# A routed two-layer kernel: the operand splits of the next tile in a new order around slice 7

**Trace summary.** The page is one execution under the profiler, slowest core; times in us unless marked ns, Lnnn a source line. Parts: engine busy times, 40 slices in busy tenths (PEclk is TensorE's granted clock), DMA queues, the critical chain, the costliest instruction groups (busy, mean ns, idle before and its releaser), DMA issues.

```text
span 2694.2 us, 49749 instructions
## 1 busy us (share of the span) xinstructions
PE 2597.3 (96%) x16172; PEld 2348.1 (87%) x16172; DVE 1828.9 (68%) x2597; ACT 1390.6 (52%) x2355; POOL 340.8 (13%) x388
## 2 busy tenths in 40 slices
PE   6999999999999999999999999999999999999998
PEld 5888888888888889888889888889888889999897
DVE  5777787777777666777667777667777664555555
ACT  3555555545555555555555555555555553433443
POOL 3334343333433000000000000000000000000000
PEclk9999999999999999999999999999999999999999
DMA  6566666666666444444444444444444443433454
GB/s 223 206 218 212 221 235 204 210 201 219 220 211 208 160 147 141 145 142 139 141 146 140 150 137 140 142 149 138 153 134 139 144 136 122 125 120 120 138 177 136
DMA packets 219661, 443.65 MB, mean 165 GB/s; under 512 B 60752, under 2 KB 60880, under 8 KB 219472
## 3 DMA queue, kind: packets, MB, share of 16 engines
q1 hardware_dynamic: 201024, 375.51, 43.1%
q0 software_dynamic: 18432, 67.12, 7.2%
q10 hardware_dynamic: 144, 0.28, 0.0%
HBM read 375.70 MB, written 67.11 MB: 164 GB/s over the span
## 4 chain that ended last, share of the span: by engine, by line
PE 88%; DVE 7%; issue 2%; ACT 1%; DMA 1%; SPq 0%; DVEq 0%; ACTq 0%
PE y_ps L459 9%; PE y_ps L461 8%; PE y_ps L460 8%; PE o_ps L459 6%; PE o_ps L460 6%; PE o_ps L461 6%; PE up_ps L459 6%; PE up_ps L460 6%; PE up_ps L461 6%; PE gate_ps L459 5%; PE gate_ps L461 5%; PE gate_ps L460 5%; PE pair_ps L460 4%; PE pair_ps L461 4%; PE pair_ps L459 4%; DVE x_lo L896 2%
## 5 line engine op out<-in xcount | busy, mean ns | idle before, releaser
L896 DVE TENSOR_TENSOR w_lo<-w_raw,w_hi 128x1792 fp32r<-128x1792 f32 (+1 forms) x281 | 517.4, 1841 | 109.1 <-ACT w_hi L639 109.0
L741 ACT ACTIVATE silu<-up,w_bias 128x256 f32<-128x256 f32 x208 | 106.1, 510 | 714.9 <-DVE up L1021 714.9
L639 ACT ACTIVATE w_hi<-w_raw 128x1792 fp32r<-128x1792 f32 (+1 forms) x281 | 427.7, 1522 | 30.8 <-DMA w_bias<-we_dram 30.0
L459 PE MATMUL y_ps<-hid_hi,d_hi 128*128 128x512 f32 (+2 forms) x1120 | 428.1, 382 | 2.6 <-DVE hid_lo L896 2.4
L461 PE MATMUL y_ps<-hid_hi,d_lo 128*128 128x512 f32 (+2 forms) x1120 | 420.8, 376 | 0.0
L460 PE MATMUL y_ps<-hid_lo,d_hi 128*128 128x512 f32 (+2 forms) x1120 | 420.1, 375 | 0.0
L459 PE MATMUL up_ps<-x_hi,w_hi 128*128 128x256 f32 (+2 forms) x1328 | 385.8, 291 | 27.6 <-DVE w_lo L896 14.1
L460 PE MATMUL up_ps<-x_lo,w_hi 128*128 128x256 f32 (+2 forms) x1328 | 386.5, 291 | 0.0
L461 PE MATMUL up_ps<-x_hi,w_lo 128*128 128x256 f32 (+2 forms) x1328 | 386.4, 291 | 0.0
L459 PE MATMUL gate_ps<-x_hi,w_hi 128*128 128x256 f32 (+2 forms) x1120 | 333.4, 298 | 45.9 <-DVE x_lo L896 42.5
L461 PE MATMUL gate_ps<-x_hi,w_lo 128*128 128x256 f32 (+2 forms) x1120 | 326.6, 292 | 0.0
(11 more groups left out here) (134 smaller groups left out, 5137.1 us busy)
## 6 DMA issues: line engine op xcount, KB each, us to landing
w_raw<-we_dram SPq DMA_DIRECT2D x433, 256.0 KB, 2.8
w_raw<-sums SPq DMA_DIRECT2D x208, 512.0 KB, 3.6
w_raw<-we_dram SPq DMA_DIRECT2D x208, 384.0 KB, 4.4
x_raw<-xt_dram SPq DMA_DIRECT2D x132, 256.5 KB
made<-we_dram POOLq DMA_DIRECT2D x64, 512.0 KB, 3.8
sums<-made POOLq DMA_DIRECT2D x64, 512.0 KB, 4.4
out<-late SPq DMA_DIRECT2D x128, 256.0 KB, 4.5
w_bias<-we_dram SPq DMA_DIRECT2D x283, 3.0 KB, 4.3
```

What stands on the lines that cost most here:

```text
L459: nc.tensor.matmul(ps, left_hi, right_hi, start=start, stop=False, skip_group_check=more)
L639: nc.scalar.activation(out, raw, ACT.Copy).then_inc(done, 1)
L741: nc.scalar.activation(silu[:, j % 2, HALF:N], up2[:, :], ACT.Silu, bias=bias[:, 0:1])
L896: nc.vector.tensor_tensor(out, raw, hi, ALU.subtract).then_inc(done, 1)
```

**Old kernel.**

- time, median of 3: 2694.01 us (2688.41 to 2695.79)
- the profiled execution: 2696.01 us, span 2694.2 us
- TensorE busy: 2597.3 us (96%)
- VectorE busy: 1828.9 us (68%)
- ScalarE busy: 1390.6 us (52%)
- GpSimd busy: 340.8 us (13%), all in the first third
- granted TensorE clock: 0.995

**Computes.**

```python
def _L0_cond_ref(x, opcode_onehot, W_up, b_up, W_gate, b_gate, W_down, b_down):
    expert = jnp.argmax(opcode_onehot, axis=-1)
    wu, bu = (W_up[expert], b_up[expert])
    wg, bg = (W_gate[expert], b_gate[expert])
    wd, bd = (W_down[expert], b_down[expert])
    up = jnp.einsum('bsd,bhd->bsh', x, wu) + bu[:, None, :]
    gate = jnp.einsum('bsd,bhd->bsh', x, wg) + bg[:, None, :]
    hidden = jax.nn.silu(up) * gate
    return jnp.einsum('bsh,bdh->bsd', hidden, wd) + bd[:, None, :]

def _L1_cond_ref(x, w, W_base, b_base, As, Bs):
    out = jnp.einsum('btc,oc->bto', x, W_base) + b_base
    h = jnp.einsum('btc,erc->bter', x, As)
    lora = jnp.einsum('bter,eor,be->bto', h, Bs, w)
    return out + lora * SCALING

x = x + _L0_cond_ref(x, ...)      # H = 1024
x = x + _L1_cond_ref(x, ...)
```

**Change tried.** In slice 7 of a whole tile VectorE now makes the low part of the down weights and the splits of B11 and T1 before it waits for the up2 addition, and those of B21 and T2 after it; only T3 is left behind the slice. ScalarE makes the high parts in the order B11, T1, B21, T2. In the last whole tile (`tail`), whose successor is a small tile, the same is done with the plain blocks of x. In the first tile (`lead`) the splits of T2 and T3 move to slice 6. In small tiles the last two low parts of y come after the low part of the weights for slice 1, not before it.

```diff
--- before.py
+++ after.py
@@ -693,11 +693,11 @@
                         split_hid(0, G, j)
                     if 2 <= j < 2 + L_PARTS:
                         split_l1(j - 2)
-                act.wait_ge(x_in, 16 * G * 2)
-                split_block(1, X_T2)
-                split_block(1, X_T3)
+                    if j == 6:
+                        split_block(1, X_T2)
+                        split_block(1, X_T3)
                 act.wait_ge(gate_ok, NJ)
-                for q in (X_B11, X_B21, X_T1):
+                for q in (X_B11, X_T1, X_B21):
                     split_block(1, q)
 
             def whole(k, prev, tail):
@@ -732,10 +732,10 @@
                     if j == NJ - 1:
                         act.wait_ge(x_in, 16 * G * (t + 2))
                         if tail:
-                            for c in (0, 1, 3):
+                            for c in (0, 3, 1):
                                 split_x(t + 1, G, c)
                         else:
-                            for q in (X_B11, X_B21, X_T1):
+                            for q in (X_B11, X_T1, X_B21, X_T2):
                                 split_block(t + 1, q)
                     act.wait_ge(up2_ok, r + 1)
                     nc.scalar.activation(silu[:, j % 2, HALF:N], up2[:, :], ACT.Silu, bias=bias[:, 0:1])
@@ -743,8 +743,6 @@
                         split_y(k, G, (0, 1))
                     if j == 3:
                         split_a(k, G)
-                    if j == NJ - 1 and not tail:
-                        split_block(t + 1, X_T2)
                     act.wait_ge(up_ok, s + 1)
                     nc.scalar.activation(silu[:, j % 2, 0:HALF], chain_ps[j % 2][:, 0:HALF], ACT.Silu,
                                          bias=bias[:, 0:1]).then_inc(silu_ok, 1)
@@ -911,6 +909,12 @@
                 dve.wait_ge(x_hi_ok[c], t + 1)
                 low(by_batch(x_lo[:, c, 0:n * S], n), x_chunk(t, n, c), by_batch(x_hi[:, c, 0:n * S], n), x_ok[c])
 
+            def split_next(t, q, plain):
+                if plain:
+                    split_x(t, G, q)
+                else:
+                    split_block(t, q)
+
             def token_sum(t, i):
 
                 if i == 0:
@@ -981,7 +985,10 @@
                     if 4 <= j < 6:
                         token_sum(1, 2 * j - 8)
                         token_sum(1, 2 * j - 7)
-                for q in (X_T2, X_T3, X_B11, X_B21, X_T1):
+                    if j == 6:
+                        split_block(1, X_T2)
+                        split_block(1, X_T3)
+                for q in (X_B11, X_T1, X_B21):
                     split_block(1, q)
 
             def whole(k, prev, tail):
@@ -1016,10 +1023,16 @@
                         weigh_a(k, G)
                     if j in MADE_AT:
                         drain_output(k, MADE_AT[j], o_ps)
+                    if j == NJ - 1:
+                        weights_down(s + 1, m)
+                        split_next(t + 1, X_B11, tail)
+                        split_next(t + 1, X_T1, tail)
                     dve.wait_ge(five_ok, r + 1)
                     dve.wait_ge(chain7_ok, r + 1)
-                    nc.vector.tensor_tensor(up2[:, :], chain_ps[j % 2][:, 0:HALF], five[:, :], ALU.add).then_inc(up2_ok, 1)
-                    weights_down(s + 1, m)
+                    nc.vector.tensor_tensor(up2[:, :], chain_ps[j % 2][:, 0:HALF], five[:, :],
+                                            ALU.add).then_inc(up2_ok, 1)
+                    if j < NJ - 1:
+                        weights_down(s + 1, m)
                     if j == 1:
                         y_low(k, G, 0)
                     if j == 2:
@@ -1029,11 +1042,9 @@
                     if not tail and 5 <= j < 7:
                         token_sum(t + 1, 2 * j - 9)
                     if j == NJ - 1:
-                        for q in (X_B11, X_B21):
-                            if tail:
-                                split_x(t + 1, G, q)
-                            else:
-                                split_block(t + 1, q)
+                        split_next(t + 1, X_B21, tail)
+                        if not tail:
+                            split_block(t + 1, X_T2)
                     dve.wait_ge(half_ok, r + 1)
                     dve.wait_ge(gate_ok, s + 1)
                     nc.vector.tensor_tensor(gate[:, j % 2, HALF:N], half[:, :], gate_ps[:, 0:HALF],
@@ -1047,22 +1058,20 @@
                     nc.vector.tensor_tensor(gate[:, j % 2, :], gate[:, j % 2, :], silu[:, j % 2, :],
                                             ALU.mult).then_inc(hid_f_ok, 1)
                 if tail:
-                    split_x(t + 1, G, X_T1)
                     split_hid(t, G, NJ - 1)
                     split_x(t + 1, G, X_B22)
                     drain_output(k, G - 1, o_ps)
                 else:
-                    for q in (X_T1, X_T2, X_T3):
-                        split_block(t + 1, q)
+                    split_block(t + 1, X_T3)
 
             def tile(t, n, back):
-                if back is not None:
-                    for d in range(DC // 2, DC):
-                        y_low(back, n, d)
                 for j in range(NJ):
                     s = NJ * t + j
                     m = (j + 1) % NJ
                     weights(s + 1, m, W_PLAIN)
+                    if back is not None and j == 0:
+                        for d in range(DC // 2, DC):
+                            y_low(back, n, d)
                     if back is not None and j == 2:
                         weigh_a(back, n)
                         split_a(back, n)
```

**Predicted.** The prediction took TensorE to bound the kernel, its idle time following VectorE's low-part subtractions. Terms 38.5 + 2.1 + 9.5 = 50 us, so 2694 - 50 = 2644 us, between 2637 and 2658.

**Effect.** New time over old: 0.9768, so faster.

The changed kernel takes 2631.18 us (median of 4, 2629.27 to 2633.53) against 2693.07 us: a ratio of 0.9768, 95% interval 0.9756 to 0.9781, or 62 us less, where 50 were forecast.

The account below looks back on a forecast made before the run.

Parts of the forecast that it names:

- The bound: Where the change acts: TensorE busy 96% of the span, nearly all its idle time inside the loops following VectorE's low-part subtractions.
- the fit: Before up2: two splits (1.3 us) and d_lo, 1.9 us, just fit VectorE's 2.19 us gap; T1 ready some 3 us early.
- the second half of gate: Behind up2: two splits stand where d_lo and two stood, so this half comes about 0.6 us earlier.
- the first whole tile's wait for B11: First whole tile: TensorE loses its wait for B11, 13.4 - 11.3 = 2.1 us.
- the wait for w_lo: Six small tiles: TensorE's 1.72 us wait goes once w_lo stands ahead of two low parts of y.
- something comes back: About 4 us returns as short new waits, above all in the 12 or so first tiles beside GpSimd's weight sums.
- Boundaries: Tile boundaries: the 42.5 us of first gate matmul waits for T1's low part, less about 4 coming back: 38.5 us.
- Small tiles: Six small tiles within a 14.1 us row: 1.7 us each, with some given back, 9.5 us.
- given back at the hidden product: Small tiles: some of the 1.7 us each returns at the hidden product, which now follows y; net 9.5 us.

**Why the prediction was right in kind and too small.**

**What made the kernel faster.** At 25 tile boundaries TensorE stood for 1.4 to 2.5 us, and behind the first tile for 0.6 us, until VectorE had split the operand T1. VectorE had been idle for 2.19 us shortly before, ahead of the up2 addition. The change puts the low part of the down weights and two of the next tile's splits into that gap, and the waits for T1 fall from 42.5 us in 26 times to 0.2 us. With the boundary part alone the kernel took 2644.5 us, with the small tiles' part alone 2679.5 us, with both 2631.2 us, from 2693 us: 48 us and 13 us, which add up to the 62 to within 1 us or so.

**The gap, not the order.** The prediction treated the two as one. With the new order but nothing in the gap the kernel took 2680.2 us, 12 us less: B21 became the late operand, and a tile of the part where GpSimd is idle fell only from 80.97 to 80.3 us, where the change brings it to 79.36 us. With the gap used and the old order it took 2631.2 us, the same as the change. What counts, as far as these two runs go, is how many splits are done when TensorE gets there.

**Right in the prediction.** The bound (VectorE's low parts end TensorE's waits); the fit (1.9 us of work in a gap of 2.19 us: 0.39 us of idle time is left, and 3 us between T1's split and its use were forecast, 2.93 were found); the second half of gate, forecast 0.6 us earlier, comes 1.55 us behind up2's start instead of 2.15; the first whole tile's wait for B11 shrinks from 2.17 to 0.40 us; in six small tiles the wait for w_lo goes (14.1 us to 2.2 us). Also that something comes back where the splits run beside GpSimd: the waits for hid_lo grew from 2.4 to 8.3 us, 5.9 us against about 4 forecast.

**The step that failed: the sum priced each wait at its idle row, and TensorE's clock was no term of it.** It came to 50 us; 62 were measured, and the time of 2631 us fell below the range of 2637 to 2658 us. The two terms that were too small, and the two reasons:

- *Boundaries, 38.5 us forecast, 48 us measured* (21.9 in nine tiles beside GpSimd's sums, 26.1 in sixteen where GpSimd is idle). *Small tiles, 9.5 us forecast, 13.3 us measured.* Part of their gain was to be given back at the hidden product; nothing was: the small tiles whose row says 1.72 us became 2.0 us shorter each (64.3 to 62.3 us).
- One part of the miss is TensorE's clock. Before the change it fell from 2.4 to 1.2 GHz in six places before the end, each 0.5 to 1.6 us behind a wait of 2.04 us or more; the mean granted clock of the core was 0.995 before and 0.999 after. That is 2 x (1 - 0.995) x 2694 = 27 us at half clock, against about 4 us, all of it at the very end. With each boundary wait lengthened to 2.85 us in the part where GpSimd is idle, 11 of 16 waits brought the clock down, and where it fell behind the wait such a tile took 84.0 us against 82.4 us for one with the same wait at full clock: 1.55 us for a stretch of 3.4 us, or 0.45 us for each microsecond at half clock. So 23 us less of it are worth about 10 us, an estimate from these rows. Without GpSimd's additions the first part's waits fell to 1.4 us and the low clock there went with them, and the kernel took 2671.5 us.
- The other part is what an idle row leaves out. Where GpSimd is idle the row says 1.40 us, and the tile became 1.61 us shorter. TensorE's matmuls overlap (0.28 us long, 0.12 us from start to start); behind a wait the overlap is lost at both ends: 1493.80 - 1492.12 = 1.68 us from start to start across the wait and 0.19 us to the next, instead of 0.12 us each: 1.63 us. Over the 26 boundary waits that is at most 26 x 0.21 = 5.5 us.

The two together come to about the 15.8 us by which TensorE's busy time fell with the same number of matmuls, and which the prediction left out. The small tiles' waits add 0.25 us each to the second, and the eight more waits for the low part of the hidden layer take about as much back, if each loses what the others lost, so that the split of the 15.8 us is good to a microsecond or two. TensorE's idle time fell by 46.7 us, a little less than the 50 forecast; its first product began 2.8 us later in the profiled run of the changed kernel, in a stretch that the change does not touch.

**The Trainium skill, read beside this.** "TensorE: Matmul & The Clock Gate", section "Part 1: The HAM clock gate", states that this gate has two levels, 1.2 and 2.4 GHz. It also states that the monitor behind it runs on its own time and isn't restarted by the kernel. By that the same wait may or may not cost clock, and the traces agree: 2.50 us at 423 us brought it down, 2.48 us at 508 us did not. "SBUF — State Buffer", section "SBUF: two separate sides", states that a VectorE operation with two SBUF inputs and a GpSimd operation that reads SBUF take a shared pair of ports in turn, each for a whole instruction. The traces agree as far as they go: three splits took 1.89 us without GpSimd's additions and 2.96 to 3.50 us beside them, which is why the first part's waits were the long ones.

**What stays open.** Which length of wait is safe: a single wait of 1.40 us never brought the clock down here, nor did any of the fifteen waits of 1.72 us that five of the traces show; single waits from 1.85 us did in part of the cases. Two shorter ones close together did as well: with the small tiles' part alone, and with the lengthened waits, TensorE waited 1.61 us behind the first tile and 1.32 us again about 1 us later, and in both traces the clock fell there. So the length of one wait is not the whole condition, and these runs do not say what is. How many stretches one execution has differs (the mean clock of the runs of the kernel before is 0.995 to 0.997, with times of 2698 to 2688 us), so the clock's share of the 62 us is about 10 us in the profiled run and somewhat less in others.

**What to carry to other kernels.**

Where the engine that sets the end waits for a splitter or a drain at each tile boundary, look for an idle gap of the helper just ahead of its last fixed appointment, and put as many of the next tile's operands into it as fit; which of them goes first matters little once enough are done. Price a wait of TensorE from start to start of its matmuls, not by its idle row, and where single waits come near 2 us, as here, or stand close together, look at the granted clock there. Compare busy time as well as idle time: busy time that falls with an unchanged number of matmuls is clock or overlap won back.

**What the runs showed of the hardware that was not expected.**

- A TensorE wait of 1.85 to 2.9 us in an otherwise dense stream is enough for the granted clock to fall to 1.2 GHz at it, in part of the cases: 6 of 12 such waits (1.95 to 2.50 us) in the kernel before, 11 of 16 at 2.85 us, none at a single 1.40 us. A single fall cost 1.3 to 1.55 us.
- In the kernel before, with waits of 2.04 to 2.50 us, the low clock came after the wait: TensorE had been back at work for 0.5 to 1.6 us when it fell (423.5 to about 425 us in one place), so the slow stretch stands under a busy row and not in any wait. With waits of 2.85 us six of eleven falls came in the last microsecond of the wait itself.
- A wait costs more than its idle row: 1.61 us for a row of 1.40 us, 2.0 us for one of 1.72 us.
